# First loads alone, preparation spread over the phases, and another way to two scales in a one-core transformer block

**Profiler page.** One profiled execution on the slowest core, in us unless ns is written; L12 is line 12 of the kernel. 1 busy time (PEld: TensorE's weight loads), 2 busy tenths in 40 slices (PEclk: granted clock), 3 DMA queues, 4 the chain that ended last, 5 costly groups with the idle time before them and its releaser, 6 DMA issues.

```text
span 881.4 us, 14783 instructions
## 1 busy us (share of the span) xinstructions
PE 699.8 (79%) x5387; PEld 423.5 (48%) x5392; DVE 541.5 (61%) x970; ACT 415.2 (47%) x610; POOL 192.0 (22%) x231
## 2 busy tenths in 40 slices
PE   3867999989886998899798999689894894088565
PEld 2435564656544564466455454456453543033244
DVE  4377767867762477476549674356553821669877
ACT  2423556435461543544434555234251370299775
POOL 4001222312230102210223031002000301345446
PEclk9968999999996997999999899799696765589979
DMA  8640052505231333242214323231344021000013
GB/s 254 209 150 2 16 157 74 149 6 159 49 94 27 113 98 92 57 146 71 74 41 140 89 68 92 56 91 39 94 117 136 14 53 38 0 1 1 0 60 132
DMA packets 59190, 71.83 MB, mean 81 GB/s; under 512 B 24635, under 2 KB 36079, under 8 KB 59119
## 3 DMA queue, kind: packets, MB, share of 16 engines
q1 hardware_dynamic: 52368, 68.21, 27.3%
q10 hardware_dynamic: 6751, 2.68, 1.2%
HBM read 17.74 MB, written 4.72 MB: 25 GB/s over the span
## 4 chain that ended last, share of the span: by engine, by line
PE 26%; DVE 12%; issue 6%; DMA 5%; ACT 4%; SPq 3%; POOL 1%; ACTq 0%; POOLq 0%; DVEq 0%
PE banks L723 5%; PE banks L596 3%; PE banks L670 2%; PE banks L712 2%; DMA oc<-sums 2%; PE banks L673 2%; PE banks L767 2%; DVE mneg L1133 1%; PE banks L631 1%; SPq L486 1%; PE banks L701 1%; PE banks L641 1%; DMA big<-m3t 1%; PE banks L643 1%; DVE parts L1321 1%
## 5 line engine op out<-in xcount | busy, mean ns | idle before, releaser
L1133 DVE TENSOR_REDUCE mneg<-banks 128x4 f32<-128x1024 f32 (+1 forms) x128 | 145.1, 1150 | 53.7 <-PE banks L634 53.0
L925 ACT ACTIVATE big<-banks 128x1024 f32<-128x1024 f32 (+1 forms) x128 | 123.0, 974 | 110.4 <-PE banks L663 106.9
L1394 POOL TENSOR_SCALAR_AFFINE_SELECT big<-big 128x512 f32<-128x512 f32 x128 | 84.1, 657 | 405.6 <-ACT big L925 404.9
L929 ACT ACTIVATE big<-banks 77x1024 f32<-77x1024 f32 x64 | 65.2, 1020 | 96.3 <-PE banks L673 93.5
L631 PE MATMUL banks<-big 96*128 96x256 bf16 (+1 forms) x512 | 95.4, 282 | 9.5 <-DVE mneg L1133 5.1
L1137 DVE TENSOR_REDUCE mneg<-banks 128x8 f32<-128x616 f32 x64 | 50.6, 797 | 77.7 <-PE banks L643 77.5
L596 PE MATMUL banks<-xnT,weights 128*128 128x512 f32 x192 | 94.4, 622 | 0.0
L663 PE MATMUL banks<-big 99*128 99x256 bf16 (+1 forms) x512 | 79.6, 281 | 14.8 <-DMA big<-m3t 9.2
L701 PE MATMUL banks<-big 128*17 128x256 f32 (+1 forms) x1152 | 78.3, 361 | 2.4 <-POOL big L1394 2.0
L634 PE MATMUL banks<-causal,identb 128*128 128x256 bf16 x256 | 73.1, 288 | 0.0
L663 PEld LDWEIGHTS banks<-big 99*128 99x128 bf16 x512 | 45.2, 101 | 52.7 <-issue 36.2
(11 more groups left out here) (150 smaller groups left out, 1164.5 us busy)
## 6 DMA issues: line engine op xcount, KB each, us to landing
big<-parts SPq DMA_DIRECT2D x288, 128.0 KB, 2.4
oc<-sums SPq DMA_DIRECT2D x16, 512.0 KB
oTs<-oe SPq DMA_DIRECT2D x64, 64.0 KB, 2.3
out_dram<-oTs SPq DMA_DIRECT2D x16, 256.0 KB, 2.1
xs<-in_x_dram SPq DMA_DIRECT2D x3, 1024.0 KB, 10.1
big<-oe SPq DMA_DIRECT2D x32, 64.0 KB, 2.3
oTx<-oe SPq DMA_DIRECT2D x32, 64.0 KB, 2.3
big<-kparts SPq DMA_DIRECT2D x96, 9.6 KB, 1.8
```

The source lines that it names most:

```text
L925: e.activation(pt[u].rearrange("p (i n) -> p i n", i=4)[:, :, 0:n], pair(p).rearrange("p j (s n) -> p (j s) n", s=2)[:, :, 0:n], ACT.Exp, ...
L929: e.activation(pt[u][0:KX, :].rearrange("p (s n) -> p s n", s=2), pair(p)[0:KX], ACT.Exp, scale=SCALE).then_inc(a_exp, 1)
L1133: e.tensor_reduce(M.rearrange("p (h c) -> p h c", h=4)[:, :, c], pair(p).rearrange("p j (s n) -> p (j s) n", s=2)[:, :, lo * 128:256], AX. ...
L1394: e.affine_select(out=P[:, :, 0:128], in_=P[:, :, 0:128], compare_op=ALU.is_ge, fill=0.0, base=0, pattern=[[0, 4], [1, 128]], channel_mult ...
```

**Starting point.**

| what | value |
|---|---|
| time before, median of two runs (862.68 and 879.7) | 871.19 us |
| profiled execution: time, span | 883.19 us, 881.4 us |
| TensorE busy | 699.8 us, 79% |
| VectorE busy | 541.5 us, 61% |
| ScalarE busy | 415.2 us, 47% |
| GpSimd busy | 192.0 us, 22% |
| mean granted clock of TensorE | 0.886 |
| product on ScalarE, 64 partitions and 128 | 0.67 us, 0.68 us |

**Task.**

```python
x = x + _L0_attn_ref(_layernorm(x), w_qkv, w_out)
x = x + _L0_xattn_ref(_layernorm(x), ctx, ctx, mask, Wq, bq, Wk, bk, Wv, bv, Wo, bo)
x = x + _L0_ffn_ref(_layernorm(x), clip_x, clip_down, w_gate, w_up, w_down)
...
def _act_fake_quant(x, clip_factor):
    scale = sigmoid(clip_factor) * max(abs(x)) / 127
    return clip(round(x / scale), -128, 127) * scale
xq = _act_fake_quant(x, clip_x[0])
gate = xq @ _weight_fake_quant(w_gate).T
up = xq @ _weight_fake_quant(w_up).T
h = _act_fake_quant(silu(gate) * up, clip_down[0])
return h @ _weight_fake_quant(w_down).T
```

**Modification.** Sequence 0 is loaded first; the other loads on that queue wait for it, and the attention weights load on ScalarE's queue. The first normalisation takes its reciprocal roots in two halves. The first keys' copies are issued by ScalarE's queue. The preparation for cross attention is placed into phases 1, 2, 3 and 5. The widened sums come in 16 outer rows of 8 heads instead of 8 of 16, so the rows of the attention output and of both output weights are reordered; the weight load becomes 16 transfers. The bias of the cross output is added to x before the output product rather than after it. The two maxima over partitions go through a broadcast, a product with the identity and a reduction. The gate and up weights are padded with zero columns to 768, so the last tile is whole and the rest of the hidden tile is no longer cleared. The two tables of places have new numbers.

```diff
-    if k == "root":
+    if k == "root" and s[3:] == (0, NC):
         return ("norm", BEHIND["scaled"], ("scaled", s[1], s[2], 0))
...
+    return [("stats", kind, b, c) for c in range(NC)] + [("root", kind, b, 0, NC)]
+
+
+def root_of(kind, b, c):
+
+    return ("root", kind, b, c // 4 * 4, c // 4 * 4 + 4) if (kind, b) == ("s", 0) else ("root", kind, b, 0, NC)
...
+def shift_steps(b):
+    return [("force", "norm")] + [("shift", b, c) for c in range(0, NC, 2)]
+
...
 def third_steps(b):
-    return ([("shift", b, 0)]
-            + [s for c in range(0, NC, 2) for s in (
-                [("shift", b, c + 2)] * (c < NC - 2) + [("stat3", b, c), ("stat3", b, c + 1)])]
+    return ([("stat3", b, c) for c in range(NC)]
...
 
 def last_third_steps(b):
-    return ([("shift", b, 0)]
-            + [s for c in range(0, NC, 2) for s in (
-                [("shift", b, c + 2)] * (c < NC - 2) + [("stat3", b, c), ("stat3", b, c + 1), ("centre", b, c)])]
+    return ([s for c in range(0, NC, 2) for s in (("stat3", b, c), ("stat3", b, c + 1), ("centre", b, c))]
...
     o = Order()
-    setup = ([("turnw", i, c) for i in range(4) for c in range(2)] + [("turnc", b) for b in range(NB)]
-             + [("clear",), ("masks",), ("keys", 0), ("keys", 1)])
-    first = stats_steps("s", 0) + [("more",), ("force", "norm")] + qk_steps(JOBS[0])
-    o.run(first[0:9] + first[9:])
-    o.run([("force", "proj"), ("bulk", JOBS[0], 1, 0), ("bulk", JOBS[0], 1, 1)])
-    o.run(setup[:8] + [("v", JOBS[0], 0), ("v", JOBS[0], 4)] + qk_steps(JOBS[1]) + [("force", "proj")])
-    o.run([s for _, s in sorted(over((0, 1), max_steps(0)) + over((0, 1), setup[8:]), key=lambda it: it[0])])
+    setup = [[("turnw", i, c) for c in range(2)] for i in range(4)] + [
+        [("turnc", b) for b in range(NB)], [("masks",)], [("keys", 0)], [("keys", 1)]]
+    setup_at = {p: setup[2 * i:2 * i + 2] for i, p in enumerate((1, 2, 3, 5))}
+    xload_at = {1: 2, 6: 3}
+    o.run([("clear",)] + [("stats", "s", 0, c) for c in range(4)] + [("root", "s", 0, 0, 4)]
+          + [("stats", "s", 0, c) for c in range(4, NC)] + [("root", "s", 0, 4, NC), ("scaled", "s", 0, 0)]
+          + [("ones", r) for r in range(4)] + [("mix",), ("force", "norm")])
+    o.run(qk_steps(JOBS[0]) + [("force", "proj"), ("bulk", JOBS[0], 1, 0), ("bulk", JOBS[0], 1, 1)])
+    o.run([s for _, s in sorted(over((0, 1), max_steps(0)) + over(PLACE["qk first"], qk_steps(JOBS[1]))
+                                + over(PLACE["v first"], [("v", JOBS[0], 0), ("v", JOBS[0], 4)]), key=lambda it: it[0])])
+    o.run([("force", "proj")])
...
+            if kind == "x" and job[2] == 0:
+                put(over(PLACE["shift"], shift_steps(job[1])))
...
+        if p in setup_at:
+            put(over(PLACE["setup"], [step for part in setup_at[p] for step in part]))
+        if p in xload_at:
+            put([(0.0, ("xload", xload_at[p]))])
...
-        maskn = oc[:, 0:NC * KX].bitcast(I32).rearrange("p (c k) -> p c k", c=NC)
+        wo_mixed = oc[:, 0:512].rearrange("p (c n) -> p c n", c=2)
+        maskn = oTx[:, 0:NC * KX].bitcast(I32).rearrange("p (c k) -> p c k", c=NC)
...
         def run_sync(e):
             e.dma_start(xs[:, 0:4, :], x_dram[:, 0:4, :]).then_inc(ld_x[0], 16)
             e.dma_start(xs[:, 4:8, :], x_dram[:, 4:8, :]).then_inc(ld_x0, 16)
-            e.dma_start(wqkvn, w_qkv.rearrange("(c p) n -> p c n", p=128)).then_inc(ld_wqkv, 16)
+            e.wait_ge(ld_x0, 16)
+            e.dma_start(xs[:, NC:2 * NC, :], x_dram[:, NC:2 * NC, :]).then_inc(ld_x[1], 16)
+            for i, w in enumerate((Wk, Wv, Wq, Wo)):
+                e.dma_start(xwn[:, i], w.rearrange("(c p) n -> p c n", p=128)).then_inc(ld_xw, 16)
+            e.dma_start(ctxn[0:KX], ctx_in.rearrange("b k d -> k b d")).then_inc(ld_ctx, 16)
...
-            e.dma_start(wo, w_out.rearrange("(c p) n -> p c n", p=128)).then_inc(ld_wo, 16)
-            for b in range(1, NB):
-                e.dma_start(xs[:, NC * b:NC * b + NC, :], x_dram[:, NC * b:NC * b + NC, :]).then_inc(ld_x[b], 16)
+            for c in range(2):
+                for h in range(8):
+                    e.dma_start(wo[h:128:8, c, :], w_out[c * 128 + 16 * h:c * 128 + 16 * h + 16, :]).then_inc(ld_wo, 16)
             for s in plan:
                 k = s[0]
-                if k == "bulk":
+                if k == "xload":
+                    b = s[1]
+                    e.dma_start(xs[:, NC * b:NC * b + NC, :], x_dram[:, NC * b:NC * b + NC, :]).then_inc(ld_x[b], 16)
+                elif k == "bulk" and s != first_keys:
...
+                    elif kind == "x":
+                        e.wait_ge(*((d_mask, 1) if f else (t_ctx, NB)))
                     for i in range(4):
-                        e.dma_start(oT[kind][f][64 * g + 16 * i:64 * g + 16 * i + 16, :],
+                        e.dma_start(oT[kind][f][4 * g + i:128:8, :],
                                     oe[32 * i:32 * i + 16, :]).then_inc(land_o[g], 16)
...
-                        e.wait_ge(d_mask, 1)
-                    e.dma_start(oc[:, :], r_dram.rearrange("h (a n) -> h a n", a=1).to_broadcast([8, HD, S])
+                        e.wait_ge(t_turnw, 8)
+                    e.dma_start(oc[:, :], r_dram.rearrange("(a h) n -> a h n", a=1).to_broadcast([HD, 8, S])
                                 ).then_inc(land_r, 16)
...
+                    if i == 3:
+                        e.wait_ge(p_mix, 1)
                     for z in range(2):
-                        t = e.transpose(bank(p)[:, z * 128:z * 128 + 128], xwn[:, i, c, z * 128:z * 128 + 128], ident[:, :])
+                        w = wo_mixed[:, c, z * 128:z * 128 + 128] if i == 3 else xwn[:, i, c, z * 128:z * 128 + 128]
+                        t = e.transpose(bank(p)[:, z * 128:z * 128 + 128], w, ident[:, :])
...
+                elif s == first_keys:
+                    job, g = s[1:3]
+                    e.wait_ge(d_p2, n_of["split", job, 1, 1])
+                    for rr in range(6):
+                        e.dma_start(ks[slot(job, g)][rr:96:6, :, :], parts[64 * g:64 * g + 64, 1, K_PART[rr], :]
+                                    ).then_inc(land_k[slot(job, g)], 16)
...
+                    if kind == "x":
+                        e.wait_ge(p_shift, n_of["shift", b, c])
                     e.tensor_tensor(x2, bank(p), x2, ALU.add).then_inc(d_out, 1)
...
-                    e.wait_ge(p_shift, n_of["shift", b, c // 2 * 2])
+                    e.wait_ge(d_out, n_of["out", "x", b, c // 2 * 2])
...
             def scales(src, j, n):
+                p = f_bank["peak", j][0]
                 e.tensor_reduce(small[:, 6 + j:7 + j], src, AX.X, ALU.max).then_inc(f_sc, 1)
-                e.wait_ge(f_pool, j + 1)
+                e.wait_ge(f_sc, n + 1)
+                e.tensor_copy(xn[:, 2, 0:128], small[:, 6 + j:7 + j].to_broadcast([128, 128])).then_inc(f_sc, 1)
+                e.wait_ge(f_peak, j + 1)
+                e.tensor_reduce(small[:, 12 + j:13 + j], bank(p)[:, 0:128], AX.X, ALU.max).then_inc(f_sc, 1)
+                e.wait_ge(f_sc, n + 3)
                 e.scalar_tensor_tensor(small[:, 8 + j:9 + j], small[:, 12 + j:13 + j], small[:, 4 + j:5 + j], const127,
                                        ALU.mult, ALU.mult).then_inc(f_sc, 1)
-                e.wait_ge(f_sc, n + 2)
+                e.wait_ge(f_sc, n + 4)
                 e.reciprocal(small[:, 10 + j:11 + j], small[:, 8 + j:9 + j]).then_inc(f_sc, 1)
...
                 elif k == "up":
                     _, blk, t0 = s
-                    w = 64 if t0 == 5 else 128
                     e.wait_ge(f_xq, blk + 1)
-                    e.wait_ge(p_wend, 1)
+                    e.wait_ge(p_wend, 2)
                     for z in range(2):
                         for i in range(2):
-                            t = e.matmul(bank(p, z)[0:w, :], wguT[:, z, i, t0 * 128:t0 * 128 + w], xqT[blk % 2][:, i, :],
+                            t = e.matmul(bank(p, z), wguT[:, z, i, t0 * 128:t0 * 128 + 128], xqT[blk % 2][:, i, :],
                                          start=(i == 0), stop=(i == 1))
                     t.then_inc(f_up, 1)
+                elif k == "peak":
+                    j = s[1]
+                    e.wait_ge(f_sc, 7 * j + 2)
+                    e.matmul(bank(p)[:, 0:128], xn[:, 2, 0:128], ident[:, :], start=True, stop=True).then_inc(f_peak, 1)
                 elif k == "dsc":
                     for i in range(2):
...
+                if k == "mix":
+                    e.wait_ge(ld_xw, 64)
+                    e.tensor_copy(wo_mixed.rearrange("p c (z d h) -> p (c z) h d", z=2, h=8),
+                                  xwn[:, 3].rearrange("p c (z h d) -> p (c z) h d", z=2, h=8)).then_inc(p_mix, 1)
+                elif k == "ones":
+                    if s[1] == 3:
+                        e.wait_ge(a_wqkv, 3)
+                    e.memset(ones[s[1]], pair_of_ones).then_inc(p_ones, 1)
...
-                    e.wait_ge(d_out, n_of["out", "x", b, c])
```

(71 more changed lines are left out.)

82 lines of the change are left out of this document (36 added, 46 removed), and 12 rows, old and new, of the table PLACE.

**Forecast.** The prediction took TensorE to nearly fill the middle (88% busy from 110 to 640 us) but not the two ends. Terms 12 - 6 + 13 + 6 = 25 us off 871 gave 846 us, range 826 to 862.

**Outcome.** Change in run time: -2.6%.

The changed kernel takes 850.7 us (median; 842.87 to 857.65) where the kernel before, run beside it, takes 877.29 us. The ratio is 0.9739, with a 95% interval of 0.9681 to 0.9796; 2.6% of 877.29 us is 23 us. The profiled execution of the changed kernel took 854.39 us, with a span of 852.2 us.

What follows compares the result with a forecast made beforehand.

Steps and rivals of the forecast that it cites:

- The start: Before the attention's first score product: it would start at about 60 us instead of 72.48 us, 12 us earlier.
- The charge for the moved preparation: In the attention phases, 88% full: the moved cross preparation's some 8 us of TensorE would cost 6 us.
- The tail: Behind the attention phases, every step on the path: shorter sums, maxima, product and early bias together save 13 us.
- the 3 forecast: In the tail: widened sums, 6.22 us from issue to use with 8 outer rows, would halve with 16, saving 3 us.
- 7.5 of 8 us: In the tail: two maxima over partitions without GpSimd save 5 us, VectorE's 128x32 product without the memset 3 us.
- Adding the bias of the cross output early: In the tail: it would take about 2 us out of the last statistics.
- The padding: At the gate and up products: next to no cost, as a half tile's product takes as long as a whole one's.
- The middle: In the attention phases: shorter waits for widened sums and the new placement save 6 us, the least certain term.
- The way to the slower side: In first phases: moved preparation and places delay the middle's chain, losing 30 us more, about 876 us; slower by over 2%: 0.05.

**Why the total came out, and which terms didn't.**

The forecast was 846 us with a range of 826 to 862: 25 us less than 871, from a start 12 us shorter, 6 us charged for the cross preparation that moves into the attention phases, 13 us in the tail behind the phases, and 6 us in the middle. The measured 850.7 us lies in the range (877.29 us before; the ratio of 0.9739 is worth 23 us). That the sum held was in part luck: the start and its charge came to nothing by phase 8 (phases count from 0, of 32) where 6 us were forecast, and the middle gave two to three times its share.

**The main cause.** Three parts carry the gain: the sums widened in 16 outer rows, the new places of the steps, and the two maxima over partitions (with the clearing of the hidden tile) taken from GpSimd. With all three put back, and the new start and the early bias kept, the kernel took 876.17 us, 0.9952 of the kernel before with an interval of 0.9885 to 1.0018, where the changed kernel is at 0.9739 (0.9681 to 0.9796). Put back one at a time they brought the ratio to 0.9927 (sums), 0.9872 (places) and 0.9816 (maxima and clearing). These three losses sum to 1.9 + 1.3 + 0.8 = 4.0% against 2.1% together, so they overlap, or part of them is scatter; the sums in 16 rows are the largest and the only one whose interval (0.9880 to 0.9974) is clear of the changed kernel's.

**The start, 12 us forecast, 8.4 us measured.** The step that failed was to count what left the start and not what the change put beside it. GpSimd's four fills of ones now run while VectorE scales, and four scalings took 6.56 us instead of 1.38 us. With three fills moved ahead of the statistics they took 1.84 us, the first score product of the attention came at 58.12 instead of 64.11 us, 14.4 us earlier than in the kernel before (72.48 us), and the kernel took 846.82 us.

**The charge for the moved preparation, 6 us forecast, 8.4 us measured.** The direction was right and the charge too low. It had rested on phases that TensorE fills to 88%; in the stretch from the first score product to phase 8, where the preparation went, TensorE is busy 164.00 of 174.90 us, 94%. Its busy time there rose by 7.8 us (156.22 to 164.00 us), about the 7.7 us that left the start (40.60 to 32.92 us), and the stretch became 8.4 us longer (166.5 to 174.9 us): the work was paid in full. With the preparation put back at the start, that stretch had 44 matmuls fewer, was busy 159.29 us and was 3.7 us shorter, the first score product came 9.7 us later, and the time was 855.28 us (ratio 0.9814, overlapping the changed kernel's). The other 3.1 us of busy time (156.22 to 159.29 us) come with about as many matmuls (1392 and 1385) at a granted clock of 0.97 instead of 0.99; why it was lower wasn't separated. The places don't explain the lost lead: with all three parts put back, the old places among them, it was gone by phase 8 too.

**The tail, 13 us forecast, 9.8 us measured.** The mechanisms were right. The widened sums gave 1.95 us of the 3 forecast (6.22 to 4.27 us): the transfer itself did halve, but some 2 us of the wait is not transfer, and the forecast had halved these too. From the reduction ahead of the exchange to the first 8-bit tile it went from 8.19 to 2.43 us (757.70 to 765.89 before, 735.76 to 738.19 after), which holds the first exchange and the product that the clearing had blocked; the second exchange went from 3.91 to 2.14 us. That makes 7.5 of 8 us. Adding the bias of the cross output early was mis-sized: it gave 0.7 us of 2, since from the first output addition to that reduction it takes 13.14 us instead of 13.81 us. The padding cost little, as forecast: the up products take 65.5 us instead of 65.0.

**The middle, 6 us forecast, 19.4 us in the profiles.** This term was mis-sized most, by a factor of two to three, and made up for the start. The profiles' spans differ by 29.2 us and the ratio is worth 23 us; if the 6 us between them all lie here, the middle gave 13 us (an estimate). The forecast took the shorter widening for a matter of the tail and a few waits. With the 8 outer rows put back, VectorE waited 29.8 us for the sums over the whole kernel instead of 17.0, TensorE idled 77.3 us instead of 67.0 in the stretch from phase 8 to the end of the phases, and the kernel took 866.32 us. That is what the shorter widening is worth beside the new places. With the old places VectorE waited 11.3 us for the sums at 16 rows, and at 8 rows 19.6 us in the kernel before and 26.8 us with all three parts put back: at 16 rows the sums are waited for longer with the new places (17.0 us) than with the old. What the widening is worth beside the old places no run separates. The other part is TensorE's busy time: with the old places 688 matmuls at the end of the phases took 97.8 us at granted clocks of 0.75 and 0.67 instead of 86.8 us at 0.86 and 0.79, and the kernel took 862.85 us. In the 49.2 us that end with the last gather of sums, the granted clock is 0.71 with only the places put back and 0.67 both in the kernel before and with all three parts put back, with 270 to 272 matmuls; in the five profiles with the new places it is 0.74 to 0.80, with 265. That the places move the clock fits these eight profiles and isn't proved by them, since the clock also varies between executions of one kernel: over the whole span it is 0.896 to 0.920 in twelve of the changed kernel, and 0.894 to 0.905 in four with only the places put back.

**The way to the slower side** was that the moved preparation and the places cost 30 us more in the phases. The stretch up to phase 8 did become 8.4 us longer, but the later phases won more than that.

**What to carry to other kernels.**

Price a transfer that an engine's whole list of steps waits behind once for each wait that it ends, and not by its use in the tail alone: the shorter widening was forecast at 3 us in the tail, and putting the longer one back cost 10 us of idle TensorE in the phases. Split such a wait into transfer and fixed time before halving it. Work moved out of an idle start into phases that an engine fills to 94% is paid there, so count such a move as zero until a run shows otherwise. When steps are reordered, look at what now runs beside what: GpSimd's fills beside VectorE's scalings delayed the first score product by 6.0 us here, and taking the two exchanges from GpSimd gave 4.6 us (from 4.96 to 2.14 us for the first, from 3.91 to 2.14 us for the second).

**What the runs showed of the hardware that I had not expected.**

GpSimd's fill held up some of VectorE's instructions fully and others not at all. Before the change the f32 statistics of 128x256 took 0.40 us each while GpSimd filled 32x2048 ones beside them (from 3.22 to 8.50 us), and 0.39 us behind the fills. The scalings by two per-partition scalars went from 0.35 us each (1.38 us for four) to 1.64 us each beside such fills, and, with exchanges and clearing put back, a 128x32 product ended with a clearing of 64x4096: it started at 736.38 us, took 3.21 us, and the clearing ended at 739.55 us. The Trainium skill, SBUF — State Buffer, section Who interferes with whom, says that GpSimd and a VectorE instruction in a two-port mode, which `tensor_scalar` can enter, share a pair of ports: whichever starts first holds it for its whole instruction, and the other waits. The trace agrees, with 3.21 us for a product that took 0.24 us alone.

Twice as many outer rows made the widening of 512 KB a third shorter, 6.22 to 4.27 us from issue to use. The busy share of the 16 DMA engines while it ran (the number before the last), with 8 rows in the kernel before and with 16 rows in the changed kernel:

```profile
735.00:738.00 3.00, 0.00 (x0) 0.00 (x0) 0.00 (x0) 0.00 (x0) 0.00 (x0) 0.50 0.52 143
```

```profile
715.00:717.00 2.00, 0.00 (x0) 0.00 (x0) 0.00 (x0) 0.00 (x0) 0.00 (x0) 0.50 0.92 262
```

The engines are busy from 734.1 to 738.2 us before and from 715.0 to 717.0 us after, so the transfer itself went from 4.1 to 2.0 us. The other 2.1 and 2.3 us, between issue and first packet and between last packet and use, stayed. The Trainium skill, DMA: Bandwidth & Descriptors, section Rules for kernel authors, says that an outermost dimension below 16 confines a transfer to at most that many engines; the trace agrees, with half the engines' time busy at 8 rows and nearly all of it at 16.

Sixteen transfers of 16 rows each occupied their queue for 10.02 us, 0.63 us each, where the one transfer of the same weight took 0.44 us to issue before. With three of GpSimd's fills moved ahead of the statistics this came to matter: the last split that the first copies of queries and keys read ended at 27.26 us, but that queue's first copy started at 31.53 us, when the 16 transfers (21.43 to 31.48 us) were through.
